# Flipping part of the adjacency rows inside the first layer instead of before it

### What is the reference?

```python
# first layer, for each graph: W = adj, U is 2048 x 16
Ws = 0.5 * (W + swapaxes(W))
A = sigmoid(U @ U.T)
K = Ws * A
d = rsqrt(max(K.sum(-1), EPS))
x = layernorm(x + w_scale * ((K * d[:, None] * d[None, :]) @ x))
# layers 2 to 4 use adj again, by rows and by columns, three of them 64 wide, one with two hidden 128-wide products
```

### What does the change do?

Row tiles 5 to 11 leave their 4 leftmost blocks, and rows 12 to 15 their 8 leftmost blocks, out of the flip ahead of the first layer. Those blocks are flipped, four at a time, in 15 units inside the first layer, while the row lies in its slot for the addition: two units in round 0, three each in rounds 1 and 2, and one each in rounds 3 to 9. They go through PSUM banks 2 and 3 and are copied out by ScalarE. The load of rows 5 to 11 for the flip skips the blocks that are left out; rows 12 to 15 are still loaded whole. In a round with late flips TensorE takes a unit between the two logits, and the product of two rounds ago behind the second.

```diff
+    LEFT = [0] * 5 + [G] * 7 + [2 * G] * 4
+    FLIPS = [(I, LEFT[I] + h * (T - LEFT[I]) // 2, LEFT[I] + (h + 1) * (T - LEFT[I]) // 2)
+             for I in range(T) for h in range(2)]
+    LATE = [(I, at) for I in range(T - 1, T - SLOTS - 1, -1) for at in range(0, LEFT[I], G)] + \
+        [(I, 0) for I in range(T - SLOTS - 1, 4, -1)]
+    LATE_AT = [2, 3, 3] + [1] * 7 + [0] * (T - 10)
...
-                sp.dma_start(rows[:, I % SLOTS, :], rows_of(b, I)).then_inc(row_loaded[I % SLOTS], DMA)
+                at = 0 if I >= T - SLOTS else LEFT[I] * P
+                sp.dma_start(rows[:, I % SLOTS, at:N], rows_of(b, I)[:, at:N]).then_inc(row_loaded[I % SLOTS], DMA)
...
+                if LEFT[J + SLOTS]:
+                    sp.wait_ge(late_flipped, b * len(LATE) + last_late(J + SLOTS))
...
-                    for j in range(T // 2):
+                    _, lo, hi = FLIPS[2 * I + h]
+                    for j in range(hi - lo):
...
+            def flip_late(b, u):
+
+                I, at = LATE[u]
+                pe.wait_ge(row_loaded[I % SLOTS], K_loaded(b, I))
+                if u >= 2:
+                    pe.wait_ge(late_ready, b * len(LATE) + u - 1)
+                elif b:
+                    pe.wait_ge(post_read, b * X_ALL)
+                for j in range(G):
+                    last = pe.transpose(ps[:, 2 + u % 2, j * P:(j + 1) * P],
+                                        rows[:, I % SLOTS, (at + j) * P:(at + j + 1) * P], ident[:, :])
+                last.then_inc(late_flipped, 1)
...
+                unit = 0
+                for i in range(T):
+                    logits(i, 0)
+                    if i and LATE_AT[i]:
+                        flip_late(b, unit)
+                        unit += 1
+                    elif i >= 2:
+                        product(i - 2, 0)
+                    logits(i, 1)
+                    if i >= 2:
+                        if LATE_AT[i]:
+                            product(i - 2, 0)
+                        product(i - 2, 1)
+                    for _ in range(LATE_AT[i] - (i > 0 and LATE_AT[i] > 0)):
+                        flip_late(b, unit)
+                        unit += 1
...
+            def keep_late(b, u):
+
+                I, at = LATE[u]
+                act.wait_ge(late_flipped, b * len(LATE) + u + 1)
+                act.activation(adjT[:, at:at + G, I * P:(I + 1) * P],
+                               ps[:, 2 + u % 2, :].rearrange("p (j n) -> p j n", n=P),
+                               ACT.Copy).then_inc(late_ready, 1)
...
+                        if h == 0 and i and LATE_AT[i]:
+                            keep_late(b, unit)
+                            unit += 1
                     if i >= 1:
                         scale_features(i - 1)
+                    for _ in range(LATE_AT[i] - (i > 0 and LATE_AT[i] > 0)):
+                        keep_late(b, unit)
+                        unit += 1
...
+                    if i == T - 2 * G:
+                        dve.wait_ge(late_ready, b * len(LATE) + 2 * SLOTS)
+                    if i == T - G:
+                        dve.wait_ge(late_ready, (b + 1) * len(LATE))
```

More of the change, by code:

```diff
@@ L170, in adjacency_stack_kernel @@
         adjT_ready = sem("adjT_ready")
+        late_flipped = sem("late_flipped")
+        late_ready = sem("late_ready")
         logits_done = sem("logits_done")
@@ L277, in K_loaded, with last_late @@
             return DMA * (b * LOADS + (T_LOADS + (T - SLOTS - 1 - J) // SLOTS + 1))
+        def last_late(I):
+            return max(u for u, (row, at) in enumerate(LATE) if row == I) + 1
         block = ctx.enter_context(nc.Block())
@@ L379, in flip_row @@
                         pe.wait_ge(adjT_ready, b * 2 * T + (2 * (I - 1) + h + 1))
-                    for j in range(T // 2):
+                    _, lo, hi = FLIPS[2 * I + h]
+                    for j in range(hi - lo):
                         last = pe.transpose(ps[:, 4 + 2 * h + j // G, (j % G) * P:(j % G + 1) * P],
-                                            rows[:, I % SLOTS, (h * T // 2 + j) * P:(h * T // 2 + j + 1) * P],
-                                            ident[:, :])
+                                            rows[:, I % SLOTS, (lo + j) * P:(lo + j + 1) * P], ident[:, :])
                     last.then_inc(row_flipped, 1)
+            def flip_late(b, u):
[9 more added lines that the diff above has]
+                last.then_inc(late_flipped, 1)
             def narrow(bank, g, feats, k):
@@ L431, in product, with logits @@
                         last.then_inc(l0_done, 1)
-                for i in range(T):
+                def logits(i, h):
                     J = T - 1 - i
[L435 to L440, removed]
+                    if i == 0:
+                        pe.wait_ge(adjT_ready, b * 2 * T + (2 * T - 1 + h))
+                    else:
+                        pe.wait_ge(k_ready, b * 2 * T + (2 * (i - 1) + h + 1))
+                    for q in (2 * h, 2 * h + 1):
                         last = pe.matmul(ps[:, 4 + q, :], ustat[:, J * P:(J + 1) * P], umov[:, q * GN:(q + 1) * GN],
                                          start=True, stop=True)
[L443 to L446, removed]
+                    last.then_inc(logits_done, 1)
+                unit = 0
[14 more added lines that the diff above has]
+                        unit += 1
+                assert unit == len(LATE)
                 for i in (T - 2, T - 1):
@@ L618, in keep_row @@
                     act.wait_ge(row_flipped, b * 2 * T + (2 * I + h + 1))
-                    act.activation(adjT[:, h * T // 2:(h + 1) * T // 2, I * P:(I + 1) * P],
-                                   ps[:, 4 + 2 * h:6 + 2 * h, :].rearrange("p a (j n) -> p (a j) n", n=P),
+                    _, lo, hi = FLIPS[2 * I + h]
+                    act.activation(adjT[:, lo:hi, I * P:(I + 1) * P],
+                                   ps[:, 4 + 2 * h:6 + 2 * h, :].rearrange("p a (j n) -> p (a j) n", n=P)[:, 0:hi - lo, :],
                                    ACT.Copy).then_inc(adjT_ready, 1)
+            def keep_late(b, u):
[4 more added lines that the diff above has]
+                               ACT.Copy).then_inc(late_ready, 1)
             def batch(b, is_last):
@@ L1053, in add_row @@
                     pool.wait_ge(row_loaded[J % SLOTS], K_loaded(b, J))
+                    if i == T - 2 * G:
+                        pool.wait_ge(late_ready, b * len(LATE) + 2 * SLOTS)
+                    if i == T - G:
+                        pool.wait_ge(late_ready, (b + 1) * len(LATE))
                     if i >= 1:
```

### Where does the old version spend its time?

One profiled execution on the slowest core, in us unless ns is written; L12 is line 12 of the kernel. 1 busy time (PEld: TensorE's weight loads), 2 busy tenths in 40 slices (PEclk: granted clock), 3 DMA queues, 4 the chain that ended last, 5 costly groups with the idle time before them and its releaser, 6 DMA issues.

```text
span 2504.1 us, 31694 instructions
## 1 busy us (share of the span) xinstructions
PE 2319.7 (93%) x11584; PEld 1303.9 (52%) x11616; DVE 1762.7 (70%) x3726; ACT 1397.1 (56%) x1610; POOL 846.2 (34%) x665
## 2 busy tenths in 40 slices
PE   6899997999989998899988999889998899988998
PEld 5158451584516745167442674427744277442763
DVE  1889538894498944889358893588836988369884
ACT  6567165671666716667166661666626665266750
POOL 1802328023270233702337023460234503255032
PEclk9999999999999999999999999999999999999999
DMA  8500274002740027400373003730037201372000
GB/s 306 185 1 1 76 243 169 1 1 76 259 153 1 1 84 263 141 1 1 108 254 126 1 4 125 258 103 1 30 117 254 89 1 51 110 260 68 1 1 9
DMA packets 70332, 246.08 MB, mean 98 GB/s; under 512 B 40614, under 2 KB 41508, under 8 KB 41508
## 3 DMA queue, kind: packets, MB, share of 16 engines
q1 hardware_dynamic: 70180, 244.08, 28.5%
HBM read 239.86 MB, written 4.19 MB: 97 GB/s over the span
## 4 chain that ended last, share of the span: by engine, by line
PE 74%; DVE 20%; ACT 3%; issue 2%; DMA 1%; POOL 0%; DVEq 0%; POOLq 0%
PE ps L389 28%; DVE work L833 11%; PE ps L401 9%; PE ps L403 9%; PE ps L402 9%; PE ps L381 8%; DVE work L821 5%; PE ps L415 3%; PE ps L505 2%; ACT adjT L619 2%; PE ps L488 1%; PE ps L425 1%; PE ps L492 1%; DMA rows<-in_adj 1%; PE ps L552 1%
## 5 line engine op out<-in xcount | busy, mean ns | idle before, releaser
L931 DVE TENSOR_TENSOR adj_lo<-adjT,adj_hi 128x1024 fp32r<-128x1024 f32 x512 | 638.8, 1280 | 67.9 <-PE ps L403 42.4
L677 ACT ACTIVATE adj_hi<-adjT 128x1024 fp32r<-128x1024 f32 x512 | 540.7, 1059 | 200.2 <-PE ps L403 198.1
L401 PE MATMUL ps<-adj_hi,msg_hi 128*128 128x512 f32 x1024 | 412.4, 403 | 11.7 <-DVE adj_lo L931 9.6
L1045 POOL TENSOR_TENSOR rstd<-var,neghalf 128x4 f32<-128x4 f32 (+1 forms) x136 | 147.1, 1082 | 773.4 <-DVE var L795 685.9
L403 PE MATMUL ps<-adj_hi,msg_lo 128*128 128x512 f32 x1024 | 400.0, 391 | 0.0
L402 PE MATMUL ps<-adj_lo,msg_hi 128*128 128x512 f32 x1024 | 399.3, 390 | 0.0
L638 ACT ACTIVATE ps<-ps 128x1024 f32<-128x1024 f32 x256 | 257.5, 1008 | 200.2 <-PE ps L441 199.7
L1058 POOL TENSOR_TENSOR work<-rows,adjT 128x1024 f32<-128x1024 f32 x128 | 302.3, 2362 | 68.3 <-DMA rows<-in_adj 51.3
L833 DVE SCALAR_TENSOR_TENSOR work<-ps,work 128x1024 f32<-128x1024 f32 x256 | 303.9, 1222 | 26.6 <-ACT ps L638 14.4
L619 ACT ACTIVATE adjT<-ps 128x1024 f32<-128x1024 f32 x256 | 248.6, 1021 | 120.5 <-PE ps L381 120.0
L651 ACT ACTIVATE work<-ps 128x512 f32<-128x512 f32 x96 | 57.2, 595 | 430.4 <-PE ps L389 367.6
(11 more groups left out here) (96 smaller groups left out, 2366.1 us busy)
## 6 DMA issues: line engine op xcount, KB each, us to landing
rows<-in_adj SPq DMA_DIRECT2D x224, 1024.0 KB, 4.9
xa<-in_x SPq DMA_DIRECT2D x32, 128.0 KB, 2.5
out_x<-xb SPq DMA_DIRECT2D x32, 128.0 KB, 5.4
adjT<-in_L_gnn_U SPq DMA_DIRECT2D x1, 128.0 KB, 2.8
w<-in_L_gnn_W SPq DMA_DIRECT2D x2, 64.0 KB
b1b<-in_L_gnn_b SPq DMA_DIRECT2D x1, 64.0 KB
b2b<-in_L_gnn_b SPq DMA_DIRECT2D x1, 64.0 KB
mask<-in_nodemask SPq DMA_DIRECT2D x1, 64.0 KB
```

The source lines that it names most:

```text
L401: pe.matmul(ps[:, g, :], msg_hi[:, k, :], adj_hi[:, h, o, :], start=(k == 0), stop=False)
L677: act.activation(adj_hi[:, n % HI_SLOTS, :, :], piece(n), ACT.Copy).then_inc(hi_ready, 1)
L931: dve.tensor_sub(adj_lo[:, n % LO_SLOTS, :, :], piece(n), adj_hi[:, n % HI_SLOTS, :, :].bitcast(fp32)).then_inc(lo_ready, 1)
```

### How long did it take before?

| | |
|---|---|
| time, median of 3 runs | 2501.48 us (2500.66 to 2511.15) |
| the profiled execution | 2506.04 us, span 2504.1 us |
| TensorE busy (matmul) | 2319.7 us, 93% of the span |
| VectorE busy | 1762.7 us, 70% |
| ScalarE busy | 1397.1 us, 56% |
| transposes of the flips, L381 | 2048 |
| ScalarE copy of 1024 columns out of PSUM, L619 | 256 times, 1021 ns each |
| ScalarE copy of 512 columns out of PSUM, L651 | 96 times, 595 ns each |
| loads of row tiles | 224 of 1024 KB, median 4.9 us from issue to landing |
| the chain that ended last | TensorE 74%, VectorE 20%, ScalarE 3% |

### What happened to the run time?

New time over old: 0.9835, so faster.

The changed kernel takes 2463.19 us (median of 4 runs, 2461.9 to 2467.46) against 2504.89 us for the kernel before (4 runs, 2500.66 to 2511.15), a ratio of 0.9835 with a 95% interval of 0.9814 to 0.9856: 41.7 us or 1.65% faster. The profiled execution took 2464.15 us, its span is 2461.9 us.

The account below looks back on a forecast made before the run. TensorE's transposes and ScalarE's copies pace the boundary until VectorE's chain becomes the bound. Seven boundaries give 24.5 us and the first graph 3.6 us, in sum 28 us, less 2 us for row 15's load: 2475 us, range 2460 to 2491.

Parts of the forecast that it names:

- The main cause: Boundaries between graphs: fewer transposes and shorter copies ahead of the next graph save 4.5 us each, 24.5 us on seven.
- VectorE as the new bound: Graph boundary: flips alone would save some 7 us, but VectorE's post-product, normalisation and first addition move up only about 4 us.
- One unit a round is free: First-layer rounds of 3.85 us: one unit of four transposes, 0.48 us, fits TensorE's idle 0.69 us.
- The forecast's way to a slower kernel: Rounds 1 to 9: late units delay next logits about 1 us each, giving 2537 us; slower by over 0.5%: chance 0.07.
- The first graph: Start of the kernel: skipping 7 x 256 KB of loads saves about 4.6 us, 3.6 us after the early rounds' charge.
- Row 15's load: Tail of the flips: this load may land too late for the shorter tail; 2 us taken off the sum.
- I charge 1 us there: First layer, rounds 1 and 2: three units each on a slow TensorE clock cost 1 us a graph.

### Why was the prediction right, and where a term of it was wrong?

**The forecast.** It had 2475 us, from a sum of 28 us with 2 us taken off; the kernel took 2463.19 us instead of 2504.89, 41.7 us less and only 3 us from the fast end of the range (2460 to 2491 us). The direction and the main term were right, and one term had the wrong sign.

**The main cause: right, and sized right.** The gain was forecast to come at the seven boundaries between graphs, 4.5 us each (its own terms give some 4.1 us: 3.3 us of transposes and one row shorter by 0.8 us), because TensorE's transposes for the next graph stand on the path that ends the old one. Measured: 68.1 us against 63.8 us from the fourth layer's first product to the next graph's first multiplication, 4.3 us each and 30.2 of the 42.2 us between the two traces. With only rows 5 to 11 shortened (28 transposes less among the fourth layer's products, forecast at 3.3 us) the boundary took 65.06 us, 3.06 us less; with only rows 12 to 15 shortened it took 67.02 us, 1.10 us less. With all flips shortened and every row loaded whole it took 63.8 us, so the smaller transfers have no share in this.

**VectorE as the new bound: right.** It was forecast that the normalisation of the old graph, which follows the last post-product, would cap the gain of rows 12 to 15. In the trace after, the sigmoid that the first multiplication needs is done at about 355.3 and VectorE at 356.76; with only rows 12 to 15 shortened at about 361.3 and 363.12. Before, VectorE was done first and waited 0.59 us for the sigmoid.

**One unit a round is free: right.** TensorE's idle 0.69 us of a 3.85 us round took the four transposes, with 0.23 us left; rounds 4 to 9 keep their length. The forecast's way to a slower kernel, products pushed past the next logits by 1 us in all of these rounds, did not happen; only round 3, behind round 2's units, grew from 3.85 to 4.02 us.

**The first graph: right in kind, its size not firmly shown.** 4.6 us was forecast for the shorter loads and 4.0 us came; the last flip, of row 15, started at 49.79 instead of 53.28 us. With whole loads 2.8 us of it went back. But with the same shorter loads and rows 12 to 15 flipped whole, only 1.2 us came, and the start scatters by 1.2 us between kernels that do not touch it. So no finer split is shown.

**Row 15's load: not needed.** 2 us were taken off for it. TensorE waits 0.97 us for that row at the boundary shown, hidden behind VectorE.

**The step that failed: "I charge 1 us there".** The forecast read TensorE's slow clock in rounds 1 and 2 as a state that the added units would have to live in, and charged 1 us in each of eight graphs. The eight first layers became 7.0 us shorter instead, so this term was off by 15 us; with it right, the sum would have been near the measured time. What it missed was in the trace before: round 2 lasted 4.97 us in the mean against 3.85 for the rest, VectorE waiting 0.98 us for a sigmoid whose logits stood behind a product at 1.2 GHz. That round was a cost to be won back, and the change does two things to it. The late units fill TensorE's idle time in rounds 0 and 1, where the clock used to fall in every graph (it now stays at full in three of eight and falls for a shorter spell in five); and the new order takes the product from between the logits. Either is enough, or nearly: with 28 unread transposes in that idle time and the old order, the clock stayed at full and round 2 was 3.85 us in all graphs; with the new order alone, at half clock, it was 4.15 us in the mean. With both, it was 3.90 us: 3.85 us in the first four graphs and 3.86 to 4.08 us in the last four, where the clock still fell. How much of the gain belongs to which of the two in the changed kernel is not shown, since either alone removes most of the excess.

On the clock the Trainium skill, page "TensorE: Matmul & The Clock Gate", Part 1, says that "the default state is throttled, and activity releases the throttle". By that rule, filling an idle stretch can pay for itself; the run with the unread transposes agrees, with a granted clock of 1.00 where it was 0.69 and 0.50.

### What carries over to other kernels?

Before charging added work to a stretch, look at what the idle time there costs already: rounds of one loop that last longer than their like (4.97 against 3.85 us) are a loss that the added work may remove, above all where the granted clock falls behind an idle engine. Split a boundary's gain by the wait that ends it: a shorter tail on one engine pays only up to the chain of the next (1.10 us here), while work between another layer's products pays nearly in full (3.06 of the 3.3 us that 28 transposes took). Where several units share two buffers, put one between the steps that others wait for, and not all in a row ahead of them.

### What was not expected of the hardware?

At the start of the second layer TensorE has a spell at half clock in some graphs and not in others, with code that no run touched. The window of the second graph in the kernel before:

```profile
436.00:442.00 6.00, 5.56 (x18) 1.73 (x20) 5.14 (x30) 5.90 (x7) 1.71 (x2) 0.72 0.01 3
```

Graphs with such a spell take some 172.5 us from the second layer's first product to the fourth layer's, graphs without one 170.9 us: some 1.6 us each. The kernel before had it in eight graphs of the profiled execution, the changed one in seven, the one with the unread transposes in three, where it made 7.4 us. A difference of a few us between two kernels can come from this alone.

VectorE's normalisation of the last group, four instructions of 64 columns, takes 3.05 us while GpSimd adds a row (2.35 us) beside it, and 0.98 us elsewhere in the same layer; this stands on the chain that now ends the boundary. The excess is in a single one of the four: at each of the seven boundaries, before and after, one instruction takes 2.34 to 2.49 us instead of 0.31 and ends 0.05 us after GpSimd's addition. So some 2 us of each boundary may be open to a kernel that starts that addition later; no run tried it. The Trainium skill, page "GPSIMD Engine Reference", section "1. Specifications", says that GpSimd shares its interfaces to SBUF with VectorE and that some forms of VectorE's instructions contend there. The trace agrees, with the 0.05 us by which the long instruction outlasts the addition; no run here separated the two engines, and whether this form of instruction is one of those is not shown.
